# Four graph layers in one kernel: one program for each engine instead of one block for each layer

### What is the reference?

```python
h = relu(layernorm(x));  x = x + layer0(h, adj)   # graph attention: elu(softmax(leaky(..)*adj) @ hW + beta*hW)
h = relu(layernorm(x));  x = x + layer1(h, adj)   # (adj @ h) @ W1 + bias1
h = relu(layernorm(x));  x = x + layer2(h, adj)   # 3 gated steps: a = adj @ h; z, r = sigmoid(..); hv = tanh(..)
h = relu(layernorm(x));  x = x + layer3(h, adj)   # 8-head attention masked by adj, then @ Wo + bo
```

### What was edited?

The functions of the layers no longer open a block; each returns its engine programs, and one block runs them behind one another on each engine. In place of the block's end, the first use of something from the layer before waits for just that. In addition, at the last seam: the first values are projected behind the first scores instead of ahead of them, ScalarE takes them before it norms group 1, VectorE does the masks and maxima of the first scores before the token split of group 1 and the last `add_final`, and the last group's norm moves into the first turn of layer 3. GpSimd's loop of norm factors in layer 2 runs 15 times instead of 16.

```diff
-        block = ctx.enter_context(nc.Block())          # in each of the four layers
...
 layer1, ScalarE:
             def normed(g, p):
+                act.wait_ge(behind.norm.factors_ready, g + 1)
...
+            act.wait_ge(behind.x_ready, G)
             take_y(0, 0)
 layer1, TensorE:
             def gather(g, p):
+                if isinstance(g, int) and g == 1:
+                    pe.wait_ge(behind.gated_lo, 5)
...
             def project(g, p):
+                if isinstance(g, int) and g == 0:
+                    pe.wait_ge(behind.straight_lo, 5)
+                    pe.wait_ge(behind.bias3_ready, 1)
+                    pe.wait_ge(behind.u_ready, G * GB)
 layer2, TensorE:
                 need(pe, a_lo_ready, K * C)
+                if isinstance(j, int) and j == 0 and pos == 1:
+                    pe.wait_ge(behind.x_ready, G * 2)
...
             final_h(PAIRS * TURNS, 1)
-            for b in range(GB):
-                if b % 2 == 0:
-                    pe.wait_ge(att.qT_ready, b // 2 + 1)
-                last = project_values(pe, pR[b // 2], c.wv, first_hT, b)
-                if b % 2:
-                    last.then_inc(att.v_ready, 1)
 layer2, ScalarE:
+                if isinstance(j, int) and j == 0:
+                    act.wait_ge(behind.norm.factors_ready, 2)       # in make_h0
...
-            for half in range(2):
-                act.wait_ge(att.v_ready, half + 1)
-                take_value(act, c, pR[half], half).then_inc(att.v_taken, 1)
 layer2, GpSimd:
-            with pool.Fori(0, G) as g:
+            with pool.Fori(0, G - 1) as g:
                 norm_factors(pool, c, norm, g)
 layer2, VectorE:
             finish(PAIRS - 1, TURNS - 1)
-            add_final(G - 1)
-            dve.wait_ge(x_ready, G * 2)
-            norm_statistics(dve, c, norm, G - 1)
-            norm_moments(dve, c, norm, G - 1)
 layer3, TensorE:
                 banks = token_banks(g)
-                if banks is not pT:
+                if banks is pT:
+                    pe.wait_ge(v_taken, 2)
+                else:
...
+            def first_values():
+                pe.wait_ge(behind.hv_tanh, G * STEPS * C)
+                for half in range(2):
+                    for b in (2 * half, 2 * half + 1):
+                        last = project_values(pe, pT[half], c.wv, first_hT, b)
+                    last.then_inc(v_ready, 1)
...
             scores(0, 0)
+            first_values()
             turn_tokens(1)
 layer3, ScalarE:
             def norm(g, graphs):
+                act.wait_ge(behind.norm.factors_ready, g + 1)
...
+            for half in range(2):
+                act.wait_ge(v_ready, half + 1)
+                take_value(act, c, pT[half], half).then_inc(v_taken, 1)
             norm(1, range(GB))
             take_tokens(1)
             exponentials(0, 0, range(HR))
 layer3, GpSimd:
+                if isinstance(g, int) and U == 0:
+                    norm_factors(pool, c, behind.norm, G - 1)       # end of its turn
 layer3, VectorE:
+                if isinstance(g, int) and U == 0:                   # end of its turn
+                    dve.wait_ge(behind.x_ready, G * 2)
+                    norm_statistics(dve, c, behind.norm, G - 1)
+                    norm_moments(dve, c, behind.norm, G - 1)
+            masks_and_maxima(0)
             take_tokens(1)
-            masks_and_maxima(0)
+            behind.add_final(dve, G - 1)
             totals(0, 0, range(HR))
 build:
+        @block.tensor
+        def _(pe):
+            first.tensor(pe)
+            second.tensor(pe)
+            third.tensor(pe)
+            fourth.tensor(pe)
...
```

More of the change, by code:

```diff
@@ L12 @@
 from concourse import mybir
+from collections import namedtuple
 from contextlib import ExitStack
@@ L77 @@
     pass
+Programs = namedtuple('Programs', 'sync tensor scalar gpsimd vector')
+AfterLayer0 = namedtuple('AfterLayer0', 'norm x_ready u_ready gated_lo straight_lo bias3_ready')
+AfterLayer1 = namedtuple('AfterLayer1', 'norm x_ready')
+AfterLayer2 = namedtuple('AfterLayer2', 'norm x_ready hv_tanh add_final')
 def rows_of(w):
@@ L162, with __init__ @@
 class Norm:
-    def __init__(self, nc, ctx, tag):
+    def __init__(self, nc, ctx, kept, tag):
         sb = lambda n, s: ctx.enter_context(nc.sbuf_tensor(tag + n, s, F32))
-        sem = lambda n: ctx.enter_context(nc.semaphore(tag + n))
+        sem = lambda n: kept.enter_context(nc.semaphore(tag + n))
         self.stats, self.mv = sb("stats", [128, GB, 6]), sb("mv", [128, GB, 2])
@@ L224, in layer0 @@
         sb = lambda n, s, d=F32: ctx.enter_context(nc.sbuf_tensor("l0_" + n, s, d))
-        sem = lambda n: ctx.enter_context(nc.semaphore("l0_" + n))
+        sem = lambda n: c.kept.enter_context(nc.semaphore("l0_" + n))
         bank = lambda n: ctx.enter_context(nc.psum_tensor("l0_" + n, [128, 512], F32))
@@ L247, in layer0 @@
         biases = 4 + len(b_raw)
-        norm_in, norm_out = Norm(nc, ctx, "l0_in_"), Norm(nc, ctx, "l0_out_")
+        norm_in, norm_out = Norm(nc, ctx, c.kept, "l0_in_"), Norm(nc, ctx, c.kept, "l0_out_")
         pT = [bank("pT0"), bank("pT1")]
@@ L265, in layer0, with sync_program @@
             'u_ready', 'low_ready', 'ex_ready', 'elu_ready', 'x_ready'))
-        block = ctx.enter_context(nc.Block())
-        @block.sync
-        def _(sp):
+        def sync_program(sp):
             for g in range(AHEAD, G):
@@ L283, in _, with tensor_program @@
             sp.dma_start(c.bias3[:], row_of(t['L3_gnn_bo'], D)).then_inc(biases_landed, 16)
-        @block.tensor
-        def _(pe):
+        def tensor_program(pe):
             def turn_tokens(g, p):
@@ L392, in _, with scalar_program @@
                 last.then_inc(gth.y_ready, 1)
-        @block.scalar
-        def _(act):
+        def scalar_program(act):
             def norm(g, p):
@@ L512, in _, with gpsimd_program @@
             next_norm(1)
-        @block.gpsimd
-        def _(pool):
+        def gpsimd_program(pool):
             def scale_hw(g, p):
@@ L552, in _, with vector_program @@
             norm_factors(pool, c, norm_out, G - 1)
-        @block.vector
-        def _(dve):
+        def vector_program(dve):
             flat = lambda ap: ap.rearrange("p a b -> p (a b)")
@@ L680, in _, with __init__ @@
             dve.tensor_tensor(c.bias3[:], pW[0][:, 0:D], c.bias3[:], ALU.add).then_inc(bias3_ready, 1)
+        programs = Programs(sync_program, tensor_program, scalar_program, gpsimd_program, vector_program)
+        return programs, AfterLayer0(norm_out, x_ready, u_ready, gated_lo, straight_lo, bias3_ready)
 class Gated:
-    def __init__(self, nc, ctx):
+    def __init__(self, nc, ctx, kept):
         sb = lambda n, s, d=F32: ctx.enter_context(nc.sbuf_tensor("l2_" + n, s, d))
@@ L694, in __init__, with layer1 @@
          self.a_hi_ready, self.a_lo_ready) = (
-            ctx.enter_context(nc.semaphore("l2_" + n)) for n in (
+            kept.enter_context(nc.semaphore("l2_" + n)) for n in (
                 'h0_ready', 't_ready', 'hT0_ready', 'hT_hi_ready', 'hT_lo_ready', 'a_ready', 'a_hi_ready',
                 'a_lo_ready'))
-def layer1(nc, c, gth, gat):
+def layer1(nc, c, gth, gat, behind):
     with ExitStack() as ctx:
         sb = lambda n, s, d=F32: ctx.enter_context(nc.sbuf_tensor("l1_" + n, s, d))
-        sem = lambda n: ctx.enter_context(nc.semaphore("l1_" + n))
+        sem = lambda n: c.kept.enter_context(nc.semaphore("l1_" + n))
         bank = lambda n: ctx.enter_context(nc.psum_tensor("l1_" + n, [128, 512], F32))
@@ L708, in layer1 @@
         yT = [[sb(f"yT_{n}{p}", [128, C, TOK], F32R) for n in ("hi", "lo")] for p in range(2)]
-        norm = Norm(nc, ctx, "l1_")
+        norm = Norm(nc, ctx, c.kept, "l1_")
         pY = [gth.banks, [bank(f"pY1{k}") for k in range(C)]]
@@ L841, in _ @@
                                   ).then_inc(gat.a_lo_ready, 1)
+        programs = Programs(None, tensor_program, scalar_program, gpsimd_program, vector_program)
+        return programs, AfterLayer1(norm, x_ready)
 class Attention:
@@ L885, in take_value, with layer2 @@
     return act.activation(c.v[:, 2 * half:2 * half + 2, :].rearrange("p b d -> p (b d)"), bank[:], ACT.Copy)
-def layer2(nc, c, gat, att):
+def layer2(nc, c, gat, att, behind):
     PAIRS, TURNS = G // 2, 2 * STEPS
@@ L904, in layer2 @@
         nat, hT, hT_s, aT = gat.nat, gat.hT, gat.hT_s, gat.aT
-        r, rsum, z, hv, rh, d = (sb(n, [128, C, TOK]) for n in ("r", "rsum", "z", "hv", "rh", "d"))
+        r, rsum, z, rh, hv, d = (sb(n, [128, C, TOK]) for n in ("r", "rsum", "z", "rh", "hv", "d"))
         rh_s = [sb(n, [128, C, TOK], F32R) for n in ("rh_hi", "rh_lo")]
-        norm = Norm(nc, ctx, "l2_")
+        norm = Norm(nc, ctx, c.kept, "l2_")
         first_hT = hT_s[0]
@@ L914, in layer2 @@
          rh_lo_ready, d_ready, zd_ready, new_h, f_ready, x_ready) = (
-            ctx.enter_context(nc.semaphore("l2_" + n)) for n in (
+            c.kept.enter_context(nc.semaphore("l2_" + n)) for n in (
```

(70 more changed lines are left out.)

### Where does the old version spend its time?

The page is one execution under the profiler, slowest core; times in us unless marked ns, Lnnn a source line. Parts: engine busy times, 40 slices in busy tenths (PEclk is TensorE's granted clock), DMA queues, the critical chain, the costliest instruction groups (busy, mean ns, idle before and its releaser), DMA issues. The chain is left out here.

```text
span 1464.0 us, 27802 instructions
## 1 busy us (share of the span) xinstructions
PE 1399.1 (96%) x9561; PEld 1188.3 (81%) x9561; DVE 1074.7 (73%) x2017; ACT 978.0 (67%) x1826; POOL 467.3 (32%) x494
## 2 busy tenths in 40 slices
PE   4999969999999999999999999999997999999997
PEld 2666669888888888888888888888886888888886
DVE  3799989946665766756766667667667898898895
ACT  4888866555665656656566565656556888888885
POOL 2589978700000000100100001001005556655664
PEclk9999989999999999999999999999998999999998
DMA  9100000000000000000000000000000000000001
GB/s 311 37 0 0 0 1 1 0 1 1 1 1 0 0 0 0 0 0 0 0 0 0 0 0 0 0 0 1 1 1 8 24 21 29 21 21 29 21 25 34
DMA packets 23086, 21.63 MB, mean 15 GB/s; under 512 B 3328, under 2 KB 22144, under 8 KB 23040
## 3 DMA queue, kind: packets, MB, share of 16 engines
q1 hardware_dynamic: 23040, 21.05, 4.4%
HBM read 12.66 MB, written 8.39 MB: 14 GB/s over the span
## 5 line engine op out<-in xcount | busy, mean ns | idle before, releaser
L197 POOL TENSOR_TENSOR l_ve<-l_mv,eps 128x4 f32<-128x4 f32 x32 | 14.9, 465 | 773.2 <-DVE l_mv L189 773.0
L1178 DVE TENSOR_TENSOR l_aT_lo<-l_pT,l_aT_hi 128x512 fp32r<-128x512 f32 x94 | 63.6, 690 | 120.8 <-ACT l_aT_hi L1093 120.8
L1531 POOL TENSOR_TENSOR l_logit<-l_logit,l_top 128x512 f32<-128x512 f32 x128 | 131.8, 1040 | 61.3 <-DVE l_top L1575 56.3
L1570 DVE TENSOR_TENSOR l_logit<-l_pS,mask 128x512 f32<-128x512 f32 x128 | 84.7, 683 | 41.3 <-PE l_pS L1355 41.2
L1186 DVE TENSOR_TENSOR l_d<-l_hv,l_hT 128x1024 f32<-128x1024 f32 x48 | 58.8, 1225 | 74.6 <-ACT l_hv L1101 74.2
L1101 ACT ACTIVATE l_hv<-l_pH,bh 128x512 f32<-128x512 f32 x96 | 66.2, 689 | 68.1 <-PE l_pH L960 68.1
L1107 ACT ACTIVATE l_hT_hi<-l_hT 128x512 fp32r<-128x512 f32 x64 | 39.5, 633 | 103.4 <-DVE l_hT L1194 103.4
L1476 ACT ACTIVATE l_prob<-l_logit 128x512 f32<-128x512 f32 x128 | 80.6, 630 | 33.5 <-POOL l_logit L1531 31.1
L1000 PEld LDWEIGHTS l_pT<-adjT,l_nat 128*128 128x128 f32 x752 | 90.0, 191 | 5.4 <-issue 2.9
L1093 ACT ACTIVATE l_aT_hi<-l_pT 128x512 fp32r<-128x512 f32 x94 | 54.2, 592 | 59.5 <-PE l_pT L1000 59.5
L1000 PE MATMUL l_pT<-adjT,l_nat 128*128 128x128 f32 x752 | 92.0, 275 | 0.0
(11 more groups left out here) (259 smaller groups left out, 4553.0 us busy)
## 6 DMA issues: line engine op xcount, KB each, us to landing
x_stream<-in_x SPq DMA_DIRECT2D x16, 512.0 KB, 8.2
out<-x_stream SPq DMA_DIRECT2D x32, 256.0 KB, 2.1
l_raw_w<-in_L_gnn_w_w SPq DMA_DIRECT2D x3, 512.0 KB, 8.4
l_raw_u<-in_L_gnn_u_w SPq DMA_DIRECT2D x2, 256.0 KB, 8.5
a_bc<-in_L_gnn_a SPq DMA_DIRECT2D x1, 256.0 KB, 4.0
W<-in_L_gnn_W SPq DMA_DIRECT2D x1, 256.0 KB, 4.6
l_L_gnn_Wq<-in_L_gnn_Wq SPq DMA_DIRECT2D x1, 256.0 KB, 8.5
l_L_gnn_Wk<-in_L_gnn_Wk SPq DMA_DIRECT2D x1, 256.0 KB, 8.0
```

Of the source, the lines that this page charges most:

```text
L1178: dve.tensor_tensor(aT[1][:, k, :], pT[k][:], aT[0][:, k, :].bitcast(F32), ALU.subtract).then_inc(a_lo_ready, 1)
L1531: pool.tensor_tensor(logit[:, r], logit[:, r], bcast(top[:, r], N), ALU.subtract).then_inc(shifted, 1)
L1570: dve.tensor_tensor(logit[:, r], pS[r][:].rearrange("p (m n) -> p m n", n=N), bcast_mid(c.mask[:], M), ALU.add).then_inc(masked, 1)
```

### How long did it take before?

| what | before |
|---|---|
| median of 3 runs | 1465.67 us |
| the profiled execution: time, span | 1465.81 us, 1464.0 us |
| busy share of the span: TensorE, VectorE, ScalarE, GpSimd | 96%, 73%, 67%, 32% |
| granted TensorE clock, mean of the span | 0.984 |
| granted clock, 196 to 212 us and 212 to 230 us (layer 0 to layer 1) | 0.68, 0.91 |
| granted clock, 286 to 300 us and 300 to 320 us (layer 1 to layer 2) | 0.76, 1.00 |
| granted clock, 1100 to 1120 us and 1120 to 1142 us (layer 2 to layer 3) | 0.66, 1.00 |
| TensorE busy, 230 to 250 us, and 300 to 320 us | 20.00 of 20 us in each |
| TensorE busy, 1100 to 1120 us, and 1120 to 1142 us | 11.09 of 20 us, 21.62 of 22 us |

### What was expected?

TensorE was taken to set the time inside the layers, so gains come from when it gets its next work at each seam. 4.5 + 2 + 0.5 = 7 us gave 1458.5 us, within 1454 to 1462.

### Faster or slower?

New time over old: 0.9949, so faster.

The changed kernel takes 1458.86 us in the median (1457.88 to 1459.13 in four runs) against 1466.34 us before (1465.55 to 1468.32 in four), a ratio of 0.9949 with a 95% interval of 0.9927 to 0.997. The forecast was 1458.5 us.

What follows compares the result with a forecast made beforehand.

Steps and rivals of the forecast that it cites:

- Layer 0 to 1: Layer 0 to layer 1: second gather waits only for w3T_lo, and the clock may return sooner; 2 us together.
- The start: Layer 0 to layer 1: second gather starts at 210.5 instead of 212.06 us, waiting only for w3T_lo; 1.5 us.
- The clock's part: Layer 0 to layer 1: a shorter gap may bring TensorE back to 2.4 GHz sooner; 0.5 us.
- Layer 1 to 2: Layer 1 to layer 2: first pass waits for the last aT_lo, ending at 292.3, so gains only 0.5 us; clock stays low.
- Layer 2 to 3: Layer 2 to layer 3: first scores follow the keys, and exponentials no longer wait for GpSimd; 4.5 us.
- about one more: Layer 2 to layer 3: later exponentials no longer wait for GpSimd's 1.04 us each; about one us more.
- the other 0.3: Layer 2 to layer 3: part of the counted 4.5 us beyond the 4.2 that the exponentials make; no source stated.
- The first step: Layer 2 to layer 3: first exponential waits for ScalarE's own order, near 1107.3 instead of 1110.49 us; about 3.2 us.
- 2 to 3 more: Last seam, layer 2 to layer 3: a clock that no longer falls would give 2 to 3 us beyond the forecast.
- The way to a slower kernel: Layer 3: late sum and statistics in first turn's path, 3 us, low clock 5 more; about 1469 us; slower 0.04.
- one term too high by 1.0: The forecast gain of 4.5 us between layer 2 and layer 3.
- one too low by 1.0: The forecast gain of 2 us between layer 0 and layer 1.

### Why was the prediction right?

The forecast was a gain of 7 us, to 1458.5 us; measured were 1458.86 us against 1466.34, and 6.8 us between the two traces. The cause of the measured gain is that work at two seams no longer waits for a norm that it does not need. Before, each layer's block ended only when GpSimd had the factors of the last group's norm (211.7 us at the first seam, 1101.8 us at the last one), while TensorE's next products were ready earlier: the gather at 210.5 us, the first scores at 1100.3 us even with the values ahead of them. Of the 6.8 us, 3.04 came between layers 0 and 1, 0.39 between 1 and 2, and 3.48 between 2 and 3, less 0.1 lost behind them; the time inside the layers did not change (68.12 us in both traces for layer 1 from its third gather on, 803.06 and 803.08 us for layer 2 up to the second key copy).

What is shown by putting parts back rests on stretches of single traces. The whole times of the changed kernel with one of its parts put back (1458.93 to 1459.42 us) do not differ from its own 1458.86 by more than the executions of one kernel do.

- **Layer 0 to 1, forecast 2 us: 1.5 because the second gather waits only for the last split weight (`w3T_lo`), 0.5 because a shorter gap may bring the clock back sooner.** The start was right: the second gather came 1.52 us earlier, right behind `w3T_lo`. With only this seam's block end put back into the changed kernel it was late again by 1.68 us, counted from `bh`, the last bias sum on GpSimd. The clock's part was under-sized for this pair of traces, 1.52 us, but it is not firmly the change's: with that block's end put back the gather ran at full clock all the same (2.02 us instead of 2.81), and the loss up to the third gather was 1.81 us, not 3.0; against the other traces with the early start it was 1.6 at least. So 1.6 to 1.8 us of this seam is shown to be the change's; the rest stays open. Idle products on TensorE ahead of the block's end in the old kernel gave 1.30 us, but cannot be told from the same luck.
- **Layer 1 to 2, forecast 0.5 us.** 0.39 measured. VectorE's statistics and splits end the wait, with or without a block. The clock stayed low behind it in both traces, as forecast (0.76 in the stretch of 286 to 300 us); in five other executions it was 0.88 there, so that this held is in part chance.
- **Layer 2 to 3, forecast 4.5 us: about 3.2 because the first exponential waits for ScalarE's own order and no longer for GpSimd's shifts, and about one more because the later exponentials no longer wait for GpSimd either.** These two make 4.2; the other 0.3 has no source in the forecast. 3.48 measured. The first step was right in each of its parts: the first exponential came 3.29 us earlier behind the second key copy, and GpSimd's shifts had ended 2.9 us ahead of it. The step that failed is the "about one more". The later exponentials did close up (the last one ended 17.56 us behind the first query copy's start instead of 22.67, so 5.1 us earlier), but TensorE gained only 0.28 us by it: from the first exponential to the second scores 2.64 us instead of 2.92. Before, the second exponential had kept TensorE's weight loads waiting for only 0.41 us and the third and fourth not at all, since the second scores came between; the rest of the stretch was transposes at the lower clock, and at that clock they ran after the change too (1.94 us for eight, where 1.08 is possible). With idle products in TensorE's two gaps the clock stayed full, that stretch took 1.79 us, 1.13 less than before, and the first output came 2.73 us earlier than in the changed kernel, which is the "2 to 3 more" that the forecast gave for a clock that does not fall.
- **How firm the 3.48 us is.** In another execution with the same code at this seam, where the clock came back within the first turn, the gain up to the first output was 4.69 us, near the forecast 4.5. That the two traces compared gave a microsecond less is the clock of one execution.
- **Order or block, at the last seam.** The two parts of the change overlap. With the new order and only this block's end back, the second scores came 2.74 us earlier than before; with one program and the old order 2.67 us, in an execution whose token transposes were 0.9 us quicker by the clock; with both 3.57. The block's end has only 0.5 us to wait for once the order has taken the last norm and the values off the way. Between two executions whose clock came back at the same place, the old order lost 1.32 us up to the first output; that is one pair, so the size of the order's share over one program alone is not settled.
- **The way to a slower kernel** (the late sum and statistics of 3 us in the first turn's path, and 5 more from a low clock through the next queries and keys; on 1458.5 us these make 1466.5 and not the 1469 that the forecast named) did not come. The moved statistics fell wholly into VectorE's wait for scores, which shrank from 2.83 to 1.05 us, and the lower clock ended before the next queries and keys.

The sum, 7 us, was thus right with one term too high by 1.0 and one too low by 1.0. That they cancel is luck: the clock of a single execution moves either term by 1 us or more.

### What carries over to other kernels?

Where two stages meet at a barrier, look for the last thing that the barrier waits for and ask whether the next stage's first work needs it; here it was a norm factor of 0.2 us behind a chain on two engines. Then either move that thing behind the seam or drop the barrier: at the last seam each alone gave 2.7 of the 3.6 us up to the second scores (dropping the barrier alone did so with a luckier clock), and the two do not add up. Behind the gap that remains, read the granted clock before counting on a faster chain: here products at the lower clock kept back 2.7 us that an earlier start could have won. And before a microsecond is put down to a change, find a second execution of the same code: the clock alone moved one seam here by 1.2 us.

### What did the runs show of the hardware?

- The low stretch of the clock behind the same gap is not the same from execution to execution, where the code of the stretch is the same. Between layers 1 and 2, behind 3.15 to 3.17 us of idle TensorE, the changed kernel's first pass started at the lower level (0.77 us for a product of 512 columns) and stayed there to about 294.7 us, while the kernel with a block's end between layers 0 and 1 started at the full level (0.47, then 0.39 to 0.40 us) and fell only later (0.63 us):

```profile
287.73 0.47 PE L975 MATMUL l_pR<-l_hT_hi,u3T_hi 128*128 128x512 f32 x1 [3.15 <-DVE l_aT_lo L847]
...
289.26 0.63 PE L975 MATMUL l_pR<-l_aT_hi,w4T_hi 128*128 128x512 f32 x1
```

  The stretch from the first pass to the first z sigmoid took 14.93 and 15.00 us in the traces before and after, and 13.89 to 13.92 in the five experiments: 1.0 to 1.1 us of difference that no code explains, since variants of both kernels, before and changed, are found among the quick ones (the kernel before has 3.57 us of idle TensorE here, in both of its traces).
- ScalarE's table load took 1.28 us, and the exponential started 0.01 us behind it; from the end of the copy ahead (1102.48) to the exponential (1103.79) it is 1.31 us. The Trainium skill, in "ScalarE: Activation LUTs", section "What ACT_TABLE_LOAD costs", gives about 1283 ns for the load, which agrees, and a drain of about 1380 ns more for each switch, which this trace does not show.
